# Recurrent attention with a gate layer: scores in three fp32r products, a second row of decay factors by DMA, the sum of squares behind the chunk state

### Which function is being tuned?

```python
qc, kc = (chunked(q), chunked(k))                    # after rope
xc = chunked(v * dt[..., None])
G = jnp.cumsum(gc, axis=-1)
scores = jnp.einsum('bhnid,bhnjd->bhnij', qc, kc)
decay = jnp.where(causal, jnp.exp(G[..., :, None] - G[..., None, :]), 0.0)
y_intra = jnp.einsum('bhnij,bhnjd->bhnid', scores * decay, xc)
...
y_inter = jnp.einsum('bhnid,bhnde->bhnie', qc * jnp.exp(G)[..., None], prev)
y = (y_intra + y_inter).reshape(B, H, L, D).transpose(0, 2, 1, 3)
rms = jnp.sqrt(jnp.mean(jnp.square(y), axis=-1, keepdims=True) + RMS_EPS)
y = y / rms * gnorm_w
y = y * (gate * jax.nn.sigmoid(gate))
s = y.reshape(B, L, H * D) @ Wo.T
g = _silu(_L0_ffn_ref(xn, ...))
x = x + s * g
```

### What was edited?

1. The scores become three fp32r passes. ScalarE makes `qh` (each step) and `kTh` (each half group), VectorE `ql` and `kTl`. The last three steps of the last group keep the plain fp32 product. The transposed keys are kept in `kr`; `kT0` and `kT1` are gone.
2. ScalarE no longer takes `exp` of the decay row in each step. The exponentials of all rows are written to DRAM once, and a second broadcast DMA a step brings them. Mask and decay are computed in place in the row buffer, which `dec` was before.
3. On TensorE the chunk state comes ahead of the sum of squares in every step. On ScalarE the copies of the values move to the start of the next step, ahead of and behind the score's high part; the step lists of VectorE are reordered accordingly.
4. The last three tiles of the output get operand buffers of their own, in `cosT`, `sinT` and `raw`, and are loaded together in the last group's sixth step. The final accumulation and the product with the gate layer become `finished`, which adds in PSUM and multiplies into the tile.

```diff
-        gb = sb("gb", 2 * 512)
-        dec = sb("dec", 512)
-        eg = sb("eg", 512)
+        gb = sb("gb", 4 * 512)
...
-        kT = [sb(f"kT{i}", UNIT) for i in range(2)]
+        kTh = sb("kTh", UNIT, F32R)
+        kTl = sb("kTl", UNIT, F32R)
+        qh = sb("qh", 512, F32R)
+        ql = sb("ql", 512, F32R)
...
+        OWN = TILES - 3
+        own = [part(t, i) for t in (cosT, sinT, raw) for i in range(2)]
...
             def decay_rows(c, T, row):
-                if c > 0:
-                    sp.wait_ge(a_eg, after(T + c - 2))
-                    sp.wait_ge(g_mask, after(T + c - 2))
-                sp.dma_start(gb[:, (c % 2) * 512:(c % 2 + 1) * 512],
-                             cum_rows[bass.ds(row, 1), :].to_broadcast([P, R * C])).then_inc(gb_in[c % 2], 16)
+                if c > 1:
+                    sp.wait_ge(v_sf, after(T + c - 2))
+                    sp.wait_ge(g_qe, after(T + c - 2))
+                sp.dma_start(decay_row(c), cum_rows[bass.ds(row, 1), :].to_broadcast([P, R * C])
+                             ).then_inc(gb_in[c % 2], 16)
+                sp.dma_start(exp_row(c), exp_rows[bass.ds(row, 1), :].to_broadcast([P, R * C])
+                             ).then_inc(gb_in[c % 2], 16)
...
+                    if last and s > CU:
+                        if s == CU + 1:
+                            for c_ in range(CH - 3, CH):
+                                tile_back(j, c_)
+                            tile_back(j, CU)
...
             def scores(t, s, u):
                 if s % CU == 0:
-                    pe.wait_ge(g_k, after(u)); pe.wait_ge(g_q, after(t + CU - 1))
-                pe.wait_ge(v_dl, after(t - 1))
-                mm(heads(pS[:, :]), chunk(kT, s), chunk_of(q_v, s), True, True).then_inc(pe_s, 1)
+                    pe.wait_ge(a_kTh, after(u)); pe.wait_ge(v_kTl, after(u))
+                pe.wait_ge(a_qh, after(t)); pe.wait_ge(v_ql, after(t)); pe.wait_ge(v_dl, after(t - 1))
+                k_ = slice(s % CU * C, (s % CU + 1) * C)
+                mm3(pS[:, :], kTh[:, k_], kTl[:, k_], qh[:, :], ql[:, :], True, True).then_inc(pe_s, 1)
...
                         if s < CH - 1:
-                            scores(t + 1, s + 1, u)
+                            whole_scores(t + 1, s + 1)
...
-                    sum_squares(t)
                     if s < KEPT:
                         chunk_state(K + s, s, u)
+                    sum_squares(t)
...
-            def exp_cum(c, par, T):
-                act.wait_ge(gb_in[par % 2], 8 * T + 16 * (par // 2 + 1))
-                act.wait_ge(g_qe, after(c - 1))
-                f(eg[:, :], gb[:, (par % 2) * 512:(par % 2 + 1) * 512], ACT.Exp).then_inc(a_eg, 1)
...
+            def q_hi(c, s):
+                act.wait_ge(pe_s, after(c - 1))
+                if s % CU == 0:
+                    act.wait_ge(g_q, after(c + CU - 1))
+                f(heads(qh[:, :]), chunk_of(q_v, s), ACT.Copy).then_inc(a_qh, 1)
+
+            def keys_hi(u, t):
+                act.wait_ge(g_k, after(u)); act.wait_ge(pe_s, after(t))
+                f(kTh[:, :], kr[:, :], ACT.Copy).then_inc(a_kTh, 1)
...
+                    later = s % CU == 0 and not (first and s == 0)
+                    if later:
+                        values_hi(U + s // CU, t - 1)
                     scores_hi(t)
+                    if later:
+                        values_copy(U + s // CU, K + min(s, KEPT) - 1, v_vl)
...
+                    if h < CU - 1 and not (last and s >= CU):
+                        q_hi(t + 1, s + 1)
...
                     y_square(t, y_bank(s, last))
+                    if nxt and h == CU - 1:
+                        q_hi(t + 1, (s + 1) % CH)
...
-                if ahead and h == 3:
-                    values(un, usb, t, K + min(s, KEPT - 1))
...
+            def q_lo(c, s):
+                dve.wait_ge(a_qh, after(c))
+                tt(heads(ql[:, :]), chunk_of(q_v, s), heads(qh[:, :]).bitcast(F32), ALU.subtract).then_inc(v_ql, 1)
...
+                    if s % CU == 0:
+                        scores_lo(t)
                     if not (first and s == 0):
                         gated(t - 1, pY)
-                    scores_lo(t)
+                    if s % CU > 0:
+                        scores_lo(t)
...
+                    if look and h == 3:
+                        keys_t_lo(U + s // CU + 1)
+                    if 0 < h < CU - 1 and not (last and s >= CU):
+                        q_lo(t + 1, s + 1)
...
                     squares_lo(t)
+                    if h in (0, CU - 1) and not (last and s >= CU):
+                        q_lo(t + 1, (s + 1) % CH)
...
-            def product(j, c):
-                k = j * CH + c
-                dve.wait_ge(v_acc, after((j + 1) * GROUPS * CH - CH + c))
-                dve.wait_ge(fin_in[k % 2], (k // 2 + 1) * 32)
-                q = fg[k % 2][:, :]
-                tt(q, acc[:, c * 512:(c + 1) * 512], q, ALU.mult).then_inc(fin_m, 1)
+            def finished(j, c):
+                k = j * CH + c
+                t = (j + 1) * GROUPS * CH - CH + c
+                dve.wait_ge(pe_o, after(t)); dve.wait_ge(v_acc, after(t - 1))
+                tt(pO[:, :], pO[:, :], acc[:, c * 512:(c + 1) * 512], ALU.add).then_inc(fin_s, 1)
+                q = fin_tiles(k)[0]
+                dve.wait_ge(fin_in[fin_slot(k)], fin_loaded(k)); dve.wait_ge(fin_s, after(k))
+                tt(q, pO[:, :], q, ALU.mult).then_inc(v_acc, 1)
...
             def q_decayed(c, s):
-                pool.wait_ge(a_eg, after(c)); pool.wait_ge(pe_y, after(c - 1))
+                pool.wait_ge(pe_y, after(c - 1))
                 if s % CU == 0:
                     pool.wait_ge(g_q, after(c + CU - 1))
-                tt(heads(qe[:, :]), chunk_of(q_v, s), heads(eg[:, :]), ALU.mult).then_inc(g_qe, 1)
+                tt(heads(qe[:, :]), chunk_of(q_v, s), heads(exp_row(s)), ALU.mult).then_inc(g_qe, 1)
```

More of the change, by code:

```diff
@@ L92, in build @@
         cum_dram = nc.dram_tensor("decay_rows", (BATCH * 2 * P, C), F32, kind="Internal").ap()
+        exp_dram = nc.dram_tensor("decay_exps", (BATCH * 2 * P, C), F32, kind="Internal").ap()
         xh_dram = nc.dram_tensor("x_hi", (BATCH * P, KT * UNIT), F32, kind="Internal").ap()
@@ L97, in build @@
         cum_rows = cum_dram.rearrange("(r h) t -> r (h t)", h=R)
+        exp_rows = exp_dram.rearrange("(r h) t -> r (h t)", h=R)
         xh = sb("xh", KT * SEQ, F32R)
@@ L178, in chunk, with decay_row, exp_row @@
             return t[s // CU][:, (s % CU) * C:(s % CU + 1) * C]
+        def decay_row(c):
+            return part(gb, c % 2 * 2)
+        def exp_row(c):
+            return part(gb, c % 2 * 2 + 1)
         def heads(t):
@@ L195, in build @@
         lb = q32[:, 0:NT * 512].rearrange("p (t o) -> p t o", t=NT)
-        mix = [t[:, :].rearrange("p (t m) -> p t m", t=NT) for t in (eg, qe)]
+        mix = [t[:, :].rearrange("p (t m) -> p t m", t=NT) for t in (part(gb, 2), qe)]
         bsh = [kr[i * RANK:(i + 1) * RANK, :] for i in range(2 * BATCH)]
@@ L227, in build @@
         x_back = [sem(f"x_back{i}") for i in range(2)]
-        fin_in = [sem(f"fin_in{i}") for i in range(2)]
+        fin_in = [sem(f"fin_in{i}") for i in range(5)]
         cum_out = sem("cum_out")
         gl_out = [sem(f"gl_out{i}") for i in range(2)]
-        out_out = [sem(f"out_out{i}") for i in range(2)]
+        out_out = [sem(f"out_out{i}") for i in range(5)]
         pe_names = ("scores", "qproj", "oproj", "y", "kproj", "vproj", "cstate", "sumsq", "ktrans", "vtrans",
@@ L236, in build @@
             sem("pe_" + n) for n in pe_names]
-        act_names = ("w_hi", "expg", "decay", "ysq", "ysq_hi", "vT", "v32", "kn", "ln_ss", "rms", "y_hi",
-                     "exp_gate", "ln_gate", "sigm", "vs_hi", "s_hi")
-        (a_wh, a_eg, a_dec, a_y2, a_y2h, a_vT, a_v, a_kn, a_ln, a_r, a_yh, a_e, a_u, a_sg, a_vsh, a_dh) = act_sems = [
+        act_names = ("w_hi", "decay", "ysq", "ysq_hi", "vT", "v32", "kn", "ln_ss", "rms", "y_hi",
+                     "exp_gate", "ln_gate", "sigm", "vs_hi", "s_hi", "q_hi", "kT_hi", "v_copy")
+        (a_wh, a_dec, a_y2, a_y2h, a_vT, a_v, a_kn, a_ln, a_r, a_yh, a_e, a_u, a_sg, a_vsh, a_dh, a_qh, a_kTh, a_vc) = act_sems = [
             sem("act_" + n) for n in act_names]
         dve_names = ("scal", "negg", "s_decayed", "weighted", "rope", "w_lo", "acc", "krope", "state",
-                     "ysq_lo", "ygated", "gclamp", "vs_lo", "kn_lo", "s_lo", "v_lo")
-        (v_scal, v_neg, v_sf, v_vs, v_rope, w_lo_done, v_acc, v_kr, v_st, v_y2l, v_yg, v_gc, v_vsl, v_knl, v_dl, v_vl) = dve_sems = [
+                     "ysq_lo", "ygated", "gclamp", "vs_lo", "kn_lo", "s_lo", "v_lo", "q_lo", "kT_lo")
+        (v_scal, v_neg, v_sf, v_vs, v_rope, w_lo_done, v_acc, v_kr, v_st, v_y2l, v_yg, v_gc, v_vsl, v_knl, v_dl, v_vl, v_ql, v_kTl) = dve_sems = [
             sem("dve_" + n) for n in dve_names]
@@ L255, in build @@
```

(144 more changed lines are left out.)

12 lines of the change are left out of this document (5 added, 7 removed).

### Where does the old version spend its time?

How to read it: one execution, slowest core, us unless ns; L and a number is a source line. 1 busy time by engine, 2 the same in 40 slices (tenths; PEclk the granted TensorE clock), 3 DMA queues, 4 the chain that set the end, 5 groups by cost and what they waited for, 6 DMA issues and landing times. The chain is left out here.

```text
span 1862.2 us, 29196 instructions
## 1 busy us (share of the span) xinstructions
PE 1815.0 (97%) x8264; PEld 1449.8 (78%) x8264; DVE 1295.5 (70%) x2518; ACT 1233.1 (66%) x2395; POOL 1315.3 (71%) x1071
## 2 busy tenths in 40 slices
PE   7989999999999999999999999999999999999995
PEld 6767878788788788878787888888878887878774
DVE  4675667677766676767677767776667676766675
ACT  4565667667666767676666766766676767666663
POOL 3236777687777767777688868777776777767673
PEclk9899999999999999999999999999999999999999
DMA  7222111111211212121343212121121212111112
GB/s 258 106 82 74 52 57 54 55 58 38 68 51 54 65 41 66 31 82 39 130 147 97 78 53 61 37 68 51 55 63 43 64 32 81 39 62 55 52 63 85
DMA packets 69804, 127.83 MB, mean 69 GB/s; under 512 B 7552, under 2 KB 8400, under 8 KB 69744
## 3 DMA queue, kind: packets, MB, share of 16 engines
q1 hardware_dynamic: 69024, 125.33, 21.4%
q0 software_dynamic: 720, 1.77, 0.3%
HBM read 114.23 MB, written 12.85 MB: 68 GB/s over the span
## 5 line engine op out<-in xcount | busy, mean ns | idle before, releaser
L497 PE MATMUL pO<-wh,yq 128*128 128x512 f32 (+1 forms) x1029 | 346.0, 397 | 8.0 <-DVE acc L1165 8.0
L1516 POOL TENSOR_TENSOR yq<-yw,yq 128x512 fp32r<-128x512 f32 x127 | 206.1, 1623 | 150.2 <-ACT yq L811 146.1
L1511 POOL TENSOR_TENSOR yw<-yw,s 128x512 f32<-128x512 f32 x128 | 165.2, 1291 | 182.0 <-ACT yw L811 182.0
L1526 POOL TENSOR_TENSOR wl<-raw,wh 128x512 fp32r<-128x512 f32 x214 | 272.6, 1297 | 0.0
L1123 DVE SCALAR_TENSOR_TENSOR pS<-pS,scal,dec 128x128 f32<-128x128 f32 x512 | 144.8, 351 | 167.5 <-PE pS L497 135.5
L497 PE MATMUL pQ<-xh,wh 128*128 128x512 f32 (+1 forms) x516 | 251.4, 487 | 0.0
L497 PEld LDWEIGHTS pO<-wh,yq 128*128 128x128 f32 (+1 forms) x1029 | 194.3, 189 | 54.2 <-issue 8.4
L497 PE MATMUL pG<-xh,wh 128*128 128x512 f32 (+1 forms) x516 | 213.3, 413 | 0.0
L497 PE MATMUL pG<-xh,wl 128*128 128x512 f32 (+1 forms) x516 | 203.7, 395 | 0.0
L497 PE MATMUL pO<-wl,yq 128*128 128x512 f32 x512 | 202.8, 396 | 0.0
L497 PE MATMUL pG<-xl,wh 128*128 128x512 f32 (+1 forms) x516 | 202.0, 391 | 0.0
(11 more groups left out here) (248 smaller groups left out, 4451.7 us busy)
## 6 DMA issues: line engine op xcount, KB each, us to landing
raw<-wstream SPq DMA_DIRECT2D x224, 256.0 KB, 2.9
gb<-decay_rows SPq DMA_DIRECT2D x128, 256.0 KB, 3.2
acc<-x SPq DMA_DIRECT2D x16, 256.0 KB, 7.0
fg<-gate_layer SPq DMA_DIRECT2D x16, 256.0 KB, 3.0
fx<-x SPq DMA_DIRECT2D x16, 256.0 KB, 3.8
out<-fg SPq DMA_DIRECT2D x16, 256.0 KB, 2.1
x_hi<-xh SPq DMA_DIRECT2D x2, 1024.0 KB, 5.7
x_lo<-xl SPq DMA_DIRECT2D x2, 1024.0 KB, 7.6
```

The source lines that it names most:

```text
L497: return nc.tensor.matmul(o, l, r, start=start, stop=stop)
L1511: tt(heads(yw[:, :]), heads(yw[:, :]), chunk_of(s_v, s), ALU.mult).then_inc(g_t, 1)
L1516: tt(yl[:, :], yw[:, :], yh[:, :].bitcast(F32), ALU.subtract).then_inc(g_yl, 1)
L1526: tt(slab(wl, k), part(raw, slot), slab(wh, k).bitcast(F32), ALU.subtract).then_inc(w_lo_done, 1)
```

### What were the times without the change?

| what | before |
|---|---|
| median of 3 runs | 1865.24 us (1862.86 to 1865.49) |
| the profiled execution | 1864.34 us, its span 1862.2 us |
| busy share of the span | PE 97%, DVE 70%, ACT 66%, POOL 71% |
| granted TensorE clock, mean | 0.991 |
| bytes moved by DMA | 127.83 MB, mean 69 GB/s |
| plain fp32 score product, 128x512 | busy 15.3 us for 15 steps from 700 to 900 us |
| fp32r product, 128x512 | mean 390 to 397 ns of one, overlapping its neighbours |
| subtraction that makes a low part on DVE (sq<-pZ,sq) | mean 689 ns |
| rope's and gate's product on POOL, 128x512 | mean 1288 to 1293 ns |

### What was predicted before the run?

The prediction took TensorE alone to bound the steady state. Passes 23 us plus tail 5 us minus 1 us for stalls made 27 us saved, so 1838 us, between 1831 and 1852 us.

### Did it help?

Run time went down by 1.0%.

| what | before | after |
|---|---|---|
| median of 4 runs each | 1864.05 us | 1844.59 us (1843.39 to 1846.22) |
| ratio to before | | 0.9895, interval [0.988, 0.991] |
| the profiled execution, its span | 1864.34, 1862.2 us | 1846.22, 1844.0 us |
| granted TensorE clock, mean | 0.991 | 0.989 |

The change makes the kernel faster by 1.05%, 19.5 us between the medians. The time lies inside the stated range and is 6.6 us above the stated one. The profiled execution after the change is the slowest of its four, so the two spans differ by 18.2 us only.

The account below looks back on a forecast made before the run.

Parts of the forecast that it names:

- shorter score products on an engine that never idles: TensorE, 125 of 128 steps: three fp32r passes of 0.69 us replace a 0.87 us score product, saving 23 us.
- one more subtraction of 0.69 us a step: VectorE, each step: one more subtraction, 0.69 us if it costs what the table's does; VectorE has room.
- The way to the other side: Low half of q or y behind TensorE every step: 0.3 us idle each, 38 us, 1875 us; chance of slower 0.06.
- the tightest operand: Low half of y, ready at 802.21, only 0.5 us ahead of the output projection at 802.71.
- I allow 1 us for stalls in some steps of each half group and in the prologue: Some steps of each half group and the prologue: stalls take 1 us off the gain.
- the DMA engines' mean load (0.22): Broadcast rows: the second row doubles that load, with DMA engines at 0.22.
- 5 us to the last tiles' own buffers and early load: Tail: own tiles loaded steps earlier save 5 us, 7.97 us of wait less some 3 us for the RMS chain.
- The sum of squares behind the chunk state: TensorE order, counted against the gain: the sum of squares comes 0.7 us later behind the chunk state.

### Why the prediction came out right, and where 8 us of the gain went

**The main cause: shorter score products on an engine that never idles.** The prediction read that TensorE bounds the steady state, busy for 799.85 of 800 us at clock 1.00, and that a plain fp32 score product of 0.87 us gives way to three fp32r passes of 0.23 us each: 0.18 us a step, 23 us in all. That step held in mechanism and size: equal steps went from 11.86 to 11.68 us and from 15.10 to 14.94, and over 122 undisturbed steps the gain is 9.98 + 11.42 = 21.4 us. With one plain product put back and everything else of the change kept, the kernel took 1865.54 us, 20.95 more than with the passes and 1.0009 [0.9999, 1.0018] of the kernel before. So the passes carry all of the measured 19.5 us, and the rest of the change cancels within itself. That run keeps the new lists of ScalarE and VectorE and the exponentials by DMA: they gain nothing by themselves, but whether the passes would have fitted without them is not shown.

**The longer lists of VectorE and ScalarE did fit.** The prediction gave VectorE one more subtraction of 0.69 us a step and said that there is room. There was: from 200 to 850 us and from 1100 to 1700 us TensorE is busy without a gap. The subtraction cost more than stated, 1.03 us in the mean, which the slack took up. The way to the other side, a stall of 0.3 us in every step, did not occur; the low half of y, named as the tightest operand, was ready 0.37 us before its use in the step looked at.

**The step that failed: "I allow 1 us for stalls in some steps of each half group and in the prologue".** It is a term of the sum that was mis-sized. A single stall, in the second step of batch 0's last group, cost 7.9 us: 5.40 us of idle TensorE and the rest at a granted clock that averaged 0.83 over the step, which took 19.56 instead of 11.68 us. The cause is an edit read as harmless. Mask and decay now work in place, so the row buffer comes free only after the step's decayed scores, and the wait for it stands first in SyncE's list. Behind it stand, in this order, the operands of an output tile (0.5 MB, loaded one step earlier than before), the reload of x for the next batch (2 MB) and the next weights. The reload was asked for 4.0 us into the step instead of 3.5 us ahead of it, and the weight slab behind it took 11.38 us to land where it had taken 7.5, while ScalarE stood waiting for it for 8.11 us. With the reload ahead of the decay rows, or with the weights ahead of the reload, the kernel took 1836.29 and 1837.20 us: about 8 us less, with the same bytes. So the order of the issues decides over the stall. The slab also landed 3.9 us more slowly than before, with three more transfers of 256 KB ahead of it; what fewer bytes in the same order would do was not tried. The prediction had checked the doubled rows by the DMA engines' mean load (0.22) and by it found room; a mean over 800 us does not show who stands behind whom in one step.

Beside it the start of step 0 came 2.4 us later than before, and step 0 took 0.9 us more. The first of these is not settled: in the profiled executions of the six kernels with the same prologue that start lay between 159.03 and 162.46 us, around the 160.06 of before. The second is in all six (12.65 to 13.01 us against 11.75), and its cause was not sought.

**The tail: right in direction, the size too small, and in part for another reason.** The prediction gave 5 us to the last tiles' own buffers and early load. TensorE's wait ahead of the last output projection did fall by that, from 7.97 to 3.00 us, and the tail gained 7.8 us. With the last tile's load late again and the rest kept, waits of 7.73 us on VectorE and 8.54 us on TensorE came back, but only 3.4 us of the tail (1.8 us between the medians). The other 4.4 us belong to the remaining edits of the last steps, mostly in steps 124 to 126, and were not separated. That they came in was luck: the prediction had no term for them, and they hide part of what the stall took.

**The sum of squares behind the chunk state** was worth nothing: with the sum of squares put back ahead of the chunk state the kernel took 1844.56 against 1844.59 us. The prediction had named it only as a risk, and the runs showed neither harm nor use.

In sum: 21.4 (passes) + 7.8 (tail) - 7.7 (the step with the stall, less its own gain) - 3.3 (prologue and step 0) = 18.2 us, the difference between the two profiled spans. The predicted sum was 23 + 5 - 1 = 27 us.

### What carries over to other kernels?

On an engine without a gap a shorter piece of work is worth its difference in issue time, times its count (here 0.18 us, 125 times), and swapping two of its own products was worth nothing while no operand was late. When an edit moves the moment at which a buffer comes free, go through the list of the engine that waits for it and see what else stands behind that wait, above all at the rare places (batch boundary, last group) where large transfers join in: the average load says nothing of them. Put a large transfer that is needed late behind the small ones that are needed soon, or issue it before the wait.

### What did the hardware show beside this?

In the changed kernel VectorE's subtraction with one operand in PSUM took nearly the same time in every step, while the one with both operands in SBUF varied more than twofold. First `ql`, the low half of q (both operands in SBUF): minimum, median and maximum of one in ns, first and last start in us:

```profile
L1203 DVE TENSOR_TENSOR ql<-q,qh x125: 687/1174/1561, 160.7 to 1791.8; 128x512 fp32r<-128x512 f32 x125
```

Then `sq`, the low half of y's square (one operand in PSUM), in the same form:

```profile
L1181 DVE TENSOR_TENSOR sq<-pZ,sq x128: 623/679/693, 169.2 to 1826.2; 128x512 fp32r<-128x512 f32 x128
```

And GpSimd's product `qe`, which often runs beside ql, with mean ns after the comma:

```profile
L1597 POOL TENSOR_TENSOR qe<-q,gb 128x512 f32<-128x512 f32 x128 | 198.5, 1551 | 4.6
```

GpSimd's product had a mean of 1320 ns before the change. By the Trainium skill, "GPSIMD Engine Reference", section "8. Key points", GpSimd contends with VectorE instructions that have two SBUF inputs; the trace agrees, with medians of 1174 against 679 ns on VectorE and means of 1551 against 1320 on GpSimd. No run took GpSimd's work away, so this is what stands side by side in the traces and not an experiment.

The weight slab that came late was issued 0.7 us after the reload's second half and landed 0.6 us after it; issued ahead of the reload, it was waited for 1.61 instead of 8.11 us. By the Trainium skill, "DMA: Bandwidth & Descriptors", section "Queues, rings and completion order", each DMA engine takes the descriptors of one ring in order; both figures agree with that.
